# The mixer's scans read the identity from PSUM, and the projection tiles rotate through three banks in place of four

### What does this kernel compute?

```python
zxbcdt = (hidden_states @ W_in + b_in) * mup_vector
z, xBC, dt = ...                                   # 2048, 2048 + 2 * 256, 32 columns
xBC = silu(conv1d(xBC, conv_w, taps=4) + conv_b)   # depthwise, causal
x, Bm, Cm = ...                                    # 32 heads of 64, 8 groups of 32 states
a = exp(softplus(dt + dt_bias) * -exp(A_log))
db = dt[..., None, None] * x[..., None] * Bh[:, :, :, None, :]
states = associative_scan(lambda e1, e2: (e1[0] * e2[0], e2[0] * e1[1] + e2[1]), (a, db))
y = einsum('blhps,blhs->blhp', states, Ch) + D_param * x
y = y * silu(z)
y = y * rsqrt(mean(y * y over a group of 256) + EPS) * norm_w
out = y @ W_out + b_out
```

### Which lines change?

The identity is copied once into a PSUM bank of its own by ScalarE, and the scans read it there. The core has eight banks and all were taken, so the projection tiles get three banks in place of four: every tile number is taken modulo 3, and TensorE waits for the tile three back where it waited for the one four back. The transposes still read the identity from SBUF.

```diff
+    BANKS = 3
...
-        return Mamba.base(0 if static(b) and b == 0 else 1, g) % 4
+        return Mamba.base(0 if static(b) and b == 0 else 1, g) % Mamba.BANKS
...
+        PB = Mamba.BANKS
...
-        pi = [ctx.enter_context(nc.psum_tensor(f"m_pi{i}", [P, 512], F32)) for i in range(4)]
+        pi = [ctx.enter_context(nc.psum_tensor(f"m_pi{i}", [P, 512], F32)) for i in range(PB)]
+        ident_ps = ctx.enter_context(nc.psum_tensor("m_ident", [P, LC], F32))
...
-                if not static(tile) or tile >= 4:
-                    pe.wait_ge(tile_free, tile - 3)
+                if not static(tile) or tile >= PB:
+                    pe.wait_ge(tile_free, tile - PB + 1)
...
             def norm(tile, q, n):
                 pe.wait_ge(sq_summed, n + 1)
-                pe.wait_ge(tile_free, tile - 3)
+                pe.wait_ge(tile_free, tile - PB + 1)
...
                 for j in range(HT):
-                    pe.wait_ge(tile_free, tile + j - 3)
+                    pe.wait_ge(tile_free, tile + j - PB + 1)
...
             act.wait_ge(consts, 8)
+            A(ident_ps[:, :], ident[:, :], ACT.Identity).then_inc(ident_there, 1)
...
-                    nc.vector.tensor_tensor_scan(dec[:, s, h, :], dec[:, s, h, :], ident[:, :], 0.0,
+                    nc.vector.tensor_tensor_scan(dec[:, s, h, :], dec[:, s, h, :], ident_ps[:, :], 0.0,
                                                  ALU.mult, ALU.add).then_inc(scanned, 1)
...
+            dve.wait_ge(ident_there, 1)
             scan(0, 0, 16)
```

More of the change, by code:

```diff
@@ L756, in mamba_phase @@
         xn_in, h_in, h1_out = sem("xn_in"), sem("h_in"), sem("h1_out")
+        ident_there = sem("ident_there")
         dec_in = [sem(f"dec_in{i}") for i in range(2)]
@@ L882, in project_bc @@
                 for j, col in enumerate((2, 3, 0, 1)):
-                    project(tile + j, (q + j) % 4, 2 * ZT + col)
+                    project(tile + j, (q + j) % PB, 2 * ZT + col)
             def project_x(tile, q, g):
                 for j in range(2):
-                    project(tile + j, (q + j) % 4, ZT + 2 * g + j)
+                    project(tile + j, (q + j) % PB, ZT + 2 * g + j)
             def project_z(tile, q, g):
                 for j in range(2):
-                    project(tile + j, (q + j) % 4, 2 * g + j)
+                    project(tile + j, (q + j) % PB, 2 * g + j)
             def heads(n, s):
@@ L915, in out_project @@
                 for j in range(HT):
-                    pe.wait_ge(tile_free, tile + j - 3)
+                    pe.wait_ge(tile_free, tile + j - PB + 1)
                     cols = slice((HT * half + j) * P, (HT * half + j + 1) * P)
-                    split_mm(pi[(q + j) % 4][:, 0:L], ZT, lambda k: keep["o_hi"][:, k, cols],
+                    split_mm(pi[(q + j) % PB][:, 0:L], ZT, lambda k: keep["o_hi"][:, k, cols],
                              lambda k: keep["o_lo"][:, k, cols], lambda k: yn_hi[:, k, :], lambda k: yn_lo[:, k, :])
@@ L923, in _ @@
             project_bc(0, 0)
-            project_x(4, 0, 0)
-            project_z(6, 2, 0)
+            project_x(4, 4 % PB, 0)
+            project_z(6, 6 % PB, 0)
             def batch(b):
@@ L963, in sums @@
                         if not Mamba.starts(b, g):
-                            norm(tile + nt, (q + nt) % 4, u - 2)
+                            norm(tile + nt, (q + nt) % PB, u - 2)
                     def previous():
@@ L988, in _ @@
             heads(UNITS - 1, 1)
-            norm(end, end % 4, UNITS - 2)
-            norm(end + 1, (end + 1) % 4, UNITS - 1)
+            norm(end, end % PB, UNITS - 2)
+            norm(end + 1, (end + 1) % PB, UNITS - 1)
             for half in range(2):
-                out_project(end + 2 + HT * half, (end + 2 + HT * half) % 4, NB - 1, half)
+                out_project(end + 2 + HT * half, (end + 2 + HT * half) % PB, NB - 1, half)
         @block.scalar
@@ L1001, in pair @@
                     act.wait_ge(tile_full, tile + j + 1)
-                    ps = pi[(q + j) % 4][:, 0:L]
+                    ps = pi[(q + j) % PB][:, 0:L]
                     A(xb[:, g_slot, j, 3:L + 3], ps, ACT.Identity, scale=vm[:, ZT + c + j:ZT + c + j + 1],
@@ L1041, in gates @@
                     c = 2 * g + j
-                    A(zs[:, g % 4, j, :], pi[(q + j) % 4][:, 0:L], ACT.Silu, scale=vm[:, c:c + 1],
+                    A(zs[:, g % 4, j, :], pi[(q + j) % PB][:, 0:L], ACT.Silu, scale=vm[:, c:c + 1],
                       bias=vb[:, c:c + 1]).then_inc(tile_free, 1)
@@ L1055, in deviation @@
                     act.wait_ge(rs_done, n)
-                A(sd[:, :], pi[q % 4][:, 0:L], ACT.Sqrt, bias=eps[:, 0:1]).then_inc(tile_free, 1)
+                A(sd[:, :], pi[q % PB][:, 0:L], ACT.Sqrt, bias=eps[:, 0:1]).then_inc(tile_free, 1)
                 if not (static(n) and n == 0):
@@ L1078, in residual @@
                     k = HT * half + j
-                    A(h1[:, j, :], pi[(q + j) % 4][:, 0:L], ACT.Identity, scale=1.0 / (X_SCALE * O_SCALE),
+                    A(h1[:, j, :], pi[(q + j) % PB][:, 0:L], ACT.Identity, scale=1.0 / (X_SCALE * O_SCALE),
                       bias=bo[:, k:k + 1]).then_inc(tile_free, 1)
             act.wait_ge(consts, 8)
+            A(ident_ps[:, :], ident[:, :], ACT.Identity).then_inc(ident_there, 1)
             act.wait_ge(setup, 5)
@@ L1087, in _ @@
             silu_b(0)
-            pair_x(4, 0, 0, 0)
+            pair_x(4, 4 % PB, 0, 0)
             silu_x(2, 0, 0, 0)
-            gates(6, 2, 0, 0)
+            gates(6, 6 % PB, 0, 0)
             def batch(b):
```

### Where does the old version spend its time?

One profiled execution on the slowest core, in us unless ns is written; L12 is line 12 of the kernel. 1 busy time (PEld: TensorE's weight loads), 2 busy tenths in 40 slices (PEclk: granted clock), 3 DMA queues, 4 the chain that ended last, 5 costly groups with the idle time before them and its releaser, 6 DMA issues. The chain is left out here.

```text
span 3630.0 us, 63923 instructions
## 1 busy us (share of the span) xinstructions
PE 2970.0 (82%) x23688; PEld 2466.3 (68%) x23688; DVE 2525.9 (70%) x3306; ACT 1592.9 (44%) x2767; POOL 1334.0 (37%) x1242
## 2 busy tenths in 40 slices
PE   0554647988898888888888887886799999999999
PEld 0553535776676677667666676664588888888888
DVE  8994959889888988988898989894423233232232
ACT  0113526556555655565556556654423223232231
POOL 4661305544555464546545544561100010000100
PEclk9999869998999899899999999997899999999999
DMA  1027622222222222122122212223000000000000
GB/s 54 0 47 181 199 57 73 86 73 78 81 76 72 87 82 77 62 95 84 68 71 85 94 68 71 82 82 137 24 25 13 13 25 13 25 13 13 25 13 13
DMA packets 86299, 230.21 MB, mean 63 GB/s; under 512 B 10400, under 2 KB 28320, under 8 KB 85792
## 3 DMA queue, kind: packets, MB, share of 16 engines
q1 hardware_dynamic: 83744, 217.92, 18.5%
q10 hardware_dynamic: 2304, 8.42, 0.7%
HBM read 179.25 MB, written 47.06 MB: 62 GB/s over the span
## 5 line engine op out<-in xcount | busy, mean ns | idle before, releaser
L869 PE MATMUL m_pi<-m_xn,w_hi 128*128 128x257 f16 x4608 | 845.8, 288 | 30.9 <-DMA m_xn<-scratch_xn 17.9
L1184 DVE TENSOR_TENSOR_SCAN m_dec<-m_dec,ident 128x386 f32<-128x386 f32 x512 | 683.2, 1393 | 85.5 <-DMA m_dec<-scratch_a 83.5
L869 PE MATMUL m_pi<-m_xn,w_lo 128*128 128x257 f16 x2304 | 658.0, 286 | 0.0
L869 PEld LDWEIGHTS m_pi<-m_xn,w_hi 128*128 128x128 f16 x4608 | 464.0, 103 | 136.3 <-issue 21.3
L1166 DVE SCALAR_TENSOR_TENSOR m_acc<-m_xb,m_cw,m_acc 128x257 f32<-128x257 f32 x960 | 473.0, 560 | 81.6 <-ACT m_acc L1005 81.5
L1604 ACT ACTIVATE f_sg<-f_pg,ws_ug 128x257 f32<-128x257 f32 x256 | 122.1, 477 | 727.9 <-PE f_pg L1519 727.8
L1656 DVE SCALAR_TENSOR_TENSOR f_mid<-f_pu,ws_ug,f_sg 128x257 f32<-128x257 f32 x256 | 124.3, 486 | 437.0 <-PE f_pu L1519 437.0
L1519 PE MATMUL f_pg<-f_x,ug_hi 128*128 128x257 f16 x2048 | 355.3, 274 | 16.6 <-issue 9.6
L1519 PE MATMUL f_pu<-f_x,ug_hi 128*128 128x257 f16 x2048 | 354.3, 274 | 0.0
L1273 POOL TENSOR_TENSOR m_tailx<-m_xs,m_tailw 128x2 f32<-128x2 f32 x128 | 25.1, 196 | 867.3 <-DVE m_yg L1217 770.6
L869 PE MATMUL m_pi<-m_yn_hi,o_hi 128*128 128x257 f16 x1024 | 283.2, 277 | 5.5 <-POOL m_yn_lo L1291 5.5
(11 more groups left out here) (219 smaller groups left out, 6621.4 us busy)
## 6 DMA issues: line engine op xcount, KB each, us to landing
m_dec<-scratch_a SPq DMA_DIRECT2D x128, 772.0 KB, 4.0
p_wst<-in_W_in SPq DMA_DIRECT2D x16, 576.0 KB, 5.0
p_hb<-scratch_h SPq DMA_DIRECT2D x16, 514.0 KB, 6.0
scratch_xn<-p_xsp ACTq DMA_DIRECT2D x16, 514.0 KB, 4.6
m_xn<-scratch_xn SPq DMA_DIRECT2D x16, 514.0 KB, 4.4
m_hb<-scratch_h SPq DMA_DIRECT2D x32, 257.0 KB, 3.8
scratch_h<-m_h SPq DMA_DIRECT2D x32, 257.0 KB, 3.3
f_h<-scratch_h SPq DMA_DIRECT2D x16, 514.0 KB, 4.4
```

The source lines that it names most:

```text
L869: ins = nc.tensor.matmul(dst, w(k), x(k), start=k == 0 and m == 0, stop=k == k_tiles - 1 and m == 2)
L1184: nc.vector.tensor_tensor_scan(dec[:, s, h, :], dec[:, s, h, :], ident[:, :], 0.0, ALU.mult, ALU.add).then_inc(scanned, 1)
```

### What were the times without the change?

| | before |
|---|---|
| time, median of 3 | 3635.61 us (3634.52 to 3636.71) |
| profiled execution, its own time | 3631.61 us |
| its span | 3630.0 us |
| granted TensorE clock, mean | 0.944 |
| TensorE busy | 2970.0 us, 82% |
| VectorE busy | 2525.9 us, 70% |
| ScalarE busy | 1592.9 us, 44% |
| GpSimd busy | 1334.0 us, 37% |
| scans (L1184), 512 instructions | 683.2 us, mean 1393 ns |
| VectorE, from 1400 to 2400 us | 896.67 us of 1000 |
| TensorE, from 1400 to 2400 us | 847.08 us of 1000 |

### What did the forecast say?

The prediction took VectorE to set the pace of the mixer's plain units, with TensorE the bound at the out-projection. From 3635.6 us it took 194 for scans and added 25 for the lost bank: about 3467 us, range 3415 to 3535.

### Did it help?

Change in run time: -4.6%.

The kernel after takes 3470.45 us (3468.46 to 3473.01, 4 runs) against 3636.16 us on the same chip: a ratio of 0.9544, 95% interval 0.9527 to 0.9560. The change makes it 4.6% faster.

A forecast was written before the change was run, and what follows sets the result against it.

The forecast's parts named there:

- The main cause: Mixer scans: about 2.3 us of a four-head scan beside GpSimd's SBUF work (5.84 against 3.52 us) is contention, not recurrence.
- The saving in VectorE: Mixer scans: about 0.9 us a head instead of 1.39 us, up to 257 us of VectorE time gone.
- What of it reaches the end: Scan savings on the path, added unit by unit: some 12 us a batch, 194 us over sixteen batches.
- The cost of the lost bank: End of a batch, where ScalarE frees tiles late: 1 to 2 us a batch, some 25 us.
- TensorE's room: Plain units: TensorE waits 2.85 us and more for VectorE, so it has room for the faster scans.
- The strongest way to the other side: Scans stay at 1.39 us reading PSUM, three banks stall TensorE 3 us a batch: 3684 us; chance of slower 0.04.

### Why was the prediction right, and where it was off?

**The main cause.** Before the change a scan of VectorE read both operands from SBUF while GpSimd worked on tiles in SBUF too, and each held the other up: a scan took 1393 ns on average and up to 1985 ns. With the identity in PSUM it takes 930 ns, and never more than 960 ns. That is shown from two sides: with GpSimd's three operations beside the scans cut to two columns and the identity left in SBUF, the scan's median fell from 1325 to 936 ns and the kernel from 3643.61 to 3455.77 us; and with the identity in PSUM and all four banks kept it took 3459.17 us. The kernel after takes 3470.45 us against 3636.16 us.

The Trainium skill has it on the page "SBUF — State Buffer", section "Who interferes with whom": a VectorE instruction with two SBUF inputs contends with a GpSimd instruction that reads SBUF, one with at most one SBUF input, outside VectorE's two-port modes, does not. The traces agree, though no run here told GpSimd's reads from its writes: GpSimd's sum of squares beside the scan fell from 1142 to 659 ns too, and the weighing with its one SBUF input kept its 1750 ns (1754 ns after).

**The saving in VectorE: right for the scans, and one term was missing.** Up to 257 us was forecast, by 0.9 us a head (512 x 0.5 is 256); it was 683.2 - 444.6 = 238.6 us, by 0.93 us. The forecast put nothing on the convolutions, which read two SBUF tiles as well and lie partly beside GpSimd: they gave 33.7 us more of VectorE's busy time (473.0 to 439.3 us). How much of that reached the end was not separated.

**What of it reaches the end: right as a sum, off in its parts.** Of the saving in the scans 194 us were forecast to shorten the kernel, added up unit by unit; with the identity in PSUM and four banks kept, the mixer is 187.4 us shorter. In the sum, the scan of the unit after the out-projection was to give 2.4 us; that unit gave 0.25 us, since VectorE waits there for ScalarE's copy of a projection (1.84 us), where it had no such wait before. The two units of the out-projection gave 1.8 us where 1.0 was forecast, the unit after the border of a batch 2.4 where 1.7 was. That these misses nearly cancel is luck.

**The cost of the lost bank: right in size, incomplete in its mechanism.** Forecast 25 us; measured 24.0 us in the mixer (1766.4 against 1742.4 us with four banks kept), 15 us by the ratios of whole times, and 31.4 us in the mixer with three banks alone and the scans long. The forecast held that ScalarE frees tiles late at the end of a batch and that this by itself costs 1 to 2 us. It does free them late, TensorE waits 1.63 and 0.63 us there, but that only uses up room: at a border reached by straight code TensorE waits 4.00 us for VectorE with four banks and 2.02 us with three, and the first unit of the batch takes the same before and after, 18.06 and 18.04 us in batch 1, 18.37 and 18.35 us in the last. With TensorE's batches written out in place of its loop, the same three banks and nearly the same waits, the first unit takes 18.36 us in batches 3 to 14, less than the 18.96 us of four banks in a loop. The step that the prediction lacked is TensorE's return to the head of its loop, 5.07 to 5.86 us from its last product to its next. With four banks most of it lies beside VectorE's convolutions, and TensorE comes back 0.33 to 1.36 us after the product of VectorE that it needs; with three it comes back 3.00 to 3.80 us after it. The two together make the first unit 2.6 us longer, and only in looped batches. That the size came out right without the return is luck.

**TensorE's room: right for plain units only.** The forecast held that TensorE can follow the faster VectorE, from a wait of 2.85 us in plain units. All the gain there was got, but at the border of a batch and around the out-projection VectorE now waits for TensorE: 137.4 us for transposes where it had been 25.9 us.

**The strongest way to the other side** was that the scan's time hangs on the reading of PSUM and stays at 1.39 us, while three banks cost 3 us a batch. Its first half failed: read from PSUM a scan takes 0.93 us. Its second half was real where the scans are long: with the bank lost alone, a looped batch took 3.15 us more.

### What carries over to other kernels?

Where the same instruction takes different times in one trace, look at what another engine does beside each case; here one quiet place in a batch, 3.52 against 5.84 us, told the size of the gain, and one operand moved to PSUM took it on both engines. A buffer given up for it is paid where its owner has no slack: find the place in which tiles follow each other fastest, and look at what comes after it, a loop's return above all. Engines whose loop closes where another waits for them can be better off with straight code.

### What did the runs show of the hardware?

- Going back to the head of a loop of one batch cost TensorE 5.07 to 5.86 us from its last product to its next at the twelve returns of the changed kernel, and 3.79 to 5.80 us with three banks and the scans long; written out, it started 0.14 us after what it waited for. The Trainium skill, page "Advanced Engine Details and Errata", section "Control Flow Timing", puts a branch at about 51 to 108 ns; the waits of the changed kernel are more than forty times that, so the branch itself can be only a small part of them. In one such wait the queue of instructions moved two packets of about 16 KB, and none at the same place with the loop written out; that the wait is the loading of instructions was not tested.
- That return also goes with a lower clock: 0.50 granted for the next 3 us, 0.76 for the 7 us behind it, with three banks and with four, against 1.00 after a wait of 2.21 us. With the loop gone the mean clock of the mixer rose from 0.97 to 0.99.
- The contention worked on both sides at once. Over one scan of four heads in the kernel before VectorE lost 2.3 us (5.84 against 3.52 us), while GpSimd's operation beside it took 1.75 us in place of 1.09 us.
- Even an operation of two columns is held up. With GpSimd's operations cut to that, they took about 0.2 us each away from a scan and 0.86 to 0.91 us beside four scans with both operands in SBUF, about the length of one scan (3.69 us for the four); the scans lost 0.17 us to three of them. Beside scans that read one operand from PSUM, GpSimd's sum of squares over 257 columns took 0.64 us.
